# Recurrent stage: single VectorE tiles in the steps in place of blocks, and the deviations' turning one step later

## The diff under test

Four tiles of norm statistics, four of scaling, four of the front mixing (xx) and eight of the feed-forward mixing (ffn_mix) were put out as blocks of two or four tiles, all eight mixing tiles of the back in one step. Now each tile is a unit of its own, with a cost on VectorE, and a step takes such units only up to 1.75 in all (stats 0.65, rsqrt 0.4, scale 0.55, xx and ffn_mix 1.1). The lags behind them change by one or two steps. Of the group's operations, the last four stand one step later: turning of the deviations 13 to 14, spreading 14 to 15, scaling and gating 15 to 16. The instructions are the same in number and kind.

```diff
@@ -533,15 +533,17 @@
 SLOTS = 12
 READ_LAG = 8
 AHEAD, MOST = 3, 8.0
-COSTS = {"split": 0.0, "stats": 0.0, "rsqrt": 0.0, "turn": 0.6, "ffn_mix": 0.0, "xx": 0.0, "lora": 3.4, "rank": 3.4, "decay": 0.9,
+COSTS = {"split": 0.0, "stats": 0.0, "rsqrt": 0.0, "scale": 0.0, "turn": 0.6, "ffn_mix": 0.0, "xx": 0.0, "lora": 3.4, "rank": 3.4, "decay": 0.9,
          "mix": 0.9, "gemm": 3.4}
+VECTOR_COSTS, VECTOR_MOST = {"stats": 0.65, "rsqrt": 0.4, "scale": 0.55, "xx": 1.1, "ffn_mix": 1.1}, 1.75
 GROUP_STEPS = 10
 TAKE_Y, COEF, ADD_Y, CENTRE, VAR, RSTD, TURN_R, SPREAD_R, SCALE_Y, GATE_Y = range(GROUP_STEPS)
-GROUP_AT = (1, 5, 5, 8, 10, 10, 13, 14, 15, 15)
+GROUP_AT = (1, 5, 5, 8, 10, 10, 14, 15, 16, 16)
 
 
 def norm_units(where, item):
-    return ([(where, item, "stats", 0), (where, item, "stats", 2)] + [(where, item, "rsqrt", n) for n in range(3)])
+    return ([(where, item, "stats", m) for m in range(LT)] + [(where, item, "rsqrt", n) for n in range(2)]
+            + [(where, item, "scale", m) for m in range(LT)])
 
 
 def turn_units(where, item):
@@ -556,9 +558,17 @@
     return [("mix", item, f, c) for c in range(CT)]
 
 
+def xx_units(item):
+    return [("xx", item, c) for c in range(CT)]
+
+
+def ffn_units(item, w):
+    return [("ffn_mix", item, w, c) for c in range(CT)]
+
+
 def front_units(item):
 
-    return (turn_units("front", item) + [("xx", item), ("lora", item, 0), ("lora", item, 1)]
+    return (turn_units("front", item) + xx_units(item) + [("lora", item, 0), ("lora", item, 1)]
             + mix_units(item, DECAY) + mix_units(item, KEY) + [("rank", item)] + mix_units(item, VALUE)
             + [("decay", item, c) for c in range(CT)] + gemm_units(item, W_K) + mix_units(item, RECEPT)
             + gemm_units(item, W_V) + mix_units(item, GATE) + gemm_units(item, W_R) + gemm_units(item, W_G))
@@ -567,7 +577,7 @@
 def back_units(item):
 
     return (gemm_units(item, W_O) + norm_units("back", item) + turn_units("back", item)
-            + [("ffn_mix", item, W_FK), ("ffn_mix", item, W_FR)]
+            + ffn_units(item, W_FK) + ffn_units(item, W_FR)
             + gemm_units(item, W_FK) + gemm_units(item, W_FR) + gemm_units(item, W_FV))
 
 
@@ -578,7 +588,7 @@
 
     kind, item = unit[0], unit[1]
     if kind in ("front", "back") and unit[2] == "turn" and unit[3] == 0:
-        needs = [((kind, item, "rsqrt", 2), 4)]
+        needs = [((kind, item, "scale", LAST), 3)]
         if kind == "front":
             needs.append((("gemm", item - 3, W_FV, LAST), 0))
         else:
@@ -588,16 +598,16 @@
         return [(("gemm", item - 3, W_FR, LAST), 2), (("gemm", item - 1, W_R, LAST), 2)]
     if unit[2:] == ("rsqrt", 1):
         return [((kind, item, "rsqrt", 0), 1)]
-    if kind == "front" and unit[2:] == ("rsqrt", 2):
+    if kind == "front" and unit[2:] == ("scale", 0):
         return [((kind, item, "rsqrt", 1), 1)]
-    if kind == "back" and unit[2:] == ("rsqrt", 2):
+    if kind == "back" and unit[2:] == ("scale", 0):
         return [(("gemm", item + 2, W_R, LAST), 0), ((kind, item, "rsqrt", 1), 1)]
     if kind == "xx":
-        return [(("front", item, "turn", LAST), 1)]
+        return [(("front", item, "turn", unit[2]), 2)]
     if kind == "ffn_mix":
         return [(("back", item, "turn", LAST), 1), (("gemm", item + 2, W_G, LAST), 0)]
     if kind == "lora":
-        return [(("xx", item), 4)]
+        return [(("xx", item, LAST), 3)]
     if kind == "mix" and unit[2] == DECAY:
         return [(("lora", item, 1), 1)]
     if kind == "rank":
@@ -608,13 +618,18 @@
         return {W_K: [(("mix", item, KEY, LAST), 4)], W_V: [(("mix", item, VALUE, LAST), 4)],
                 W_R: [(("mix", item, RECEPT, LAST), 4), (("gemm", item - 2, W_O, LAST), 0)],
                 W_G: [(("mix", item, GATE, LAST), 4)], W_O: [(("group", item, LAST, GATE_Y), 3)],
-                W_FK: [(("ffn_mix", item, W_FK), 5)], W_FR: [(("ffn_mix", item, W_FR), 5)],
+                W_FK: [(("ffn_mix", item, W_FK, LAST), 3)], W_FR: [(("ffn_mix", item, W_FR, LAST), 3)],
                 W_FV: [(("gemm", item, W_FK, LAST), 4)]}[unit[2]]
     return []
 
 
 def cost(unit):
     return COSTS[unit[0] if unit[0] in COSTS else unit[2]]
+
+
+def vector_cost(unit):
+
+    return VECTOR_COSTS.get(unit[0] if unit[0] in COSTS else unit[2], 0.0)
 
 
 class Order:
@@ -685,13 +700,16 @@
                     self.put(split, T)
             self.group_steps(T)
             budget = min(budget + max(left, 0.0) / max(NREC - AHEAD - n, 1), MOST)
+            vector = 0.0
             while True:
                 ready = [s for s in streams if s and self.ready(s[0], T, streams)]
+                ready = [s for s in ready if not vector or vector + vector_cost(s[0]) <= VECTOR_MOST]
                 ready = [s for s in ready if not cost(s[0])] or (ready if budget > 0 else [])
                 if not ready:
                     break
                 unit = ready[0].pop(0)
                 budget -= cost(unit)
+                vector += vector_cost(unit)
                 left -= cost(unit)
                 self.put(unit, T)
             self.reads(T)
@@ -754,9 +772,11 @@
                 self.count("high_ready", *e[1:])
                 self.count("low_ready", *e[1:])
             elif kind == "rsqrt":
-                self.count(("norm_variance", "norm_rstd", "norm_scaled")[e[3]], *e[:2])
-            elif kind in ("ffn_mix", "xx"):
-                self.count("mix_ready", *e)
+                self.count(("norm_variance", "norm_rstd")[e[3]], *e[:2])
+            elif kind == "scale" and e[3] == LAST:
+                self.count("norm_scaled", *e[:2])
+            elif kind in ("ffn_mix", "xx") and e[-1] == LAST:
+                self.count("mix_ready", *e[:-1])
             if kind in ("gemm", "mix", "lora", "rank", "decay", "turn") or kind == "group" and e[3] in (COEF, CENTRE, VAR, TURN_R, SPREAD_R):
                 self.tile[e] = len(self.tiles)
                 self.tiles.append(e)
@@ -1124,55 +1144,57 @@
                     dve_.tensor_tensor(tb[:, :], bank[5 + counts.tile[tile] % 3], tb[:, :], ALU.mult).then_inc(sem["ring_dve"], 1)
 
             def norm_stats(e):
-                where, item, _, first = e
+                where, item, _, m = e
                 x = xw if where == "back" else xn
-                for m in (first, first + 1):
-                    if where == "back":
-                        dve_.wait_ge(sem["ring_dve"], counts("ring_dve", "gemm", item, W_O, m))
-                    elif m == 0:
-                        dve_.wait_ge(sem["front_loaded"], 16 * (item + 1))
-                    chain.step(dve_.bn_stats(stats[:, m, :], x[:, m, :]))
-
-            def norm_rsqrt(e):
-                where, item, _, n = e
+                if where == "back":
+                    dve_.wait_ge(sem["ring_dve"], counts("ring_dve", "gemm", item, W_O, m))
+                elif m == 0:
+                    dve_.wait_ge(sem["front_loaded"], 16 * (item + 1))
+                chain.step(dve_.bn_stats(stats[:, m, :], x[:, m, :]))
+
+            def norm_variance(e):
+                chain.settle()
+                for m in range(LT):
+                    aggregated = dve_.bn_aggr(mv[:, m, :], stats[:, m, :])
+                aggregated.then_inc(sem["norm_variance"], 1)
+
+            def norm_scale(e):
+                where, item, _, m = e
                 x = xw if where == "back" else xn
-                if n == 0:
-                    chain.settle()
-                    for m in range(LT):
-                        aggregated = dve_.bn_aggr(mv[:, m, :], stats[:, m, :])
-                    aggregated.then_inc(sem["norm_variance"], 1)
-                elif n == 2:
+                if m == 0:
                     dve_.wait_ge(sem["norm_rstd"], counts("norm_rstd", where, item))
                     if where == "back" and item + 2 < ITEMS:
                         dve_.wait_ge(sem["ring_mm"], counts("ring_mm", "gemm", item + 2, W_R, CT - 1))
-                    for m in range(LT):
-                        scaled = dve_.tensor_scalar(xn[:, m, :], x[:, m, :], mv[:, m, 0:1], nstd[:, 1, m:m + 1], ALU.subtract, ALU.mult)
+                scaled = dve_.tensor_scalar(xn[:, m, :], x[:, m, :], mv[:, m, 0:1], nstd[:, 1, m:m + 1], ALU.subtract, ALU.mult)
+                if m == LAST:
                     scaled.then_inc(sem["norm_scaled"], 1)
 
             def ffn_mix(e):
-                item, w = e[1:]
+                item, w, c = e[1:]
                 v, dst = (V_FK, xf[0]) if w == W_FK else (V_FR, xf[1])
-                dve_.wait_ge(sem["ring_mm"], counts("ring_mm", "back", item, "turn", CT - 1))
-                if item + 2 < ITEMS:
-                    dve_.wait_ge(sem["ring_mm"], counts("ring_mm", "gemm", item + 2, W_G, CT - 1))
-                for c in range(CT):
-                    dve_.wait_ge(sem["sx_ready"], counts("sx_ready", "back", item, "turn", c))
-                    mixed = dve_.scalar_tensor_tensor(dst[:, c, :], sx[:, c, :], vector(item, v, c),
```

(46 more changed lines are left out.)

## What the kernel has to compute

```python
def _forward(x, state, ...):
    xa = _ln(x, ln1_w, ln1_b)
    sx = jnp.concatenate([state[:, i0 + 1][:, None], xa[:, :-1]], axis=1) - xa
    xxx = xa + sx * maa_x
    t = jnp.tanh(xxx @ maa_w1).reshape(B, L, 5, -1)
    m = jnp.einsum('blfd,fdc->blfc', t, maa_w2)
    mw, mk, mv, mr, mg = (m[:, :, j] for j in range(5))
    xw = xa + sx * (maa_w + mw)          # and xk, xv, xr, xg in the same way
    ...
    w = time_decay + jnp.tanh(xw @ decay_w1) @ decay_w2
    w = jnp.exp(-jnp.exp(w)).reshape(B, L, H, S)
    r, k, v = (xr @ Wr.T), (xk @ Wk.T), (xv @ Wv.T)
    g = jax.nn.silu(xg @ Wg.T)
    def step(s, inp):
        k_l, v_l, w_l, r_l = inp
        a = k_l[..., :, None] * v_l[..., None, :]
        out = jnp.einsum('bhs,bhst->bht', r_l, faaaa * a + s)
        s_new = a + w_l[..., None] * s
        return (s_new, out)
    seq = tuple((z.transpose(1, 0, 2, 3) for z in (k, v, w, r)))
    _, outs = jax.lax.scan(step, s0, seq)
    y = outs.transpose(1, 0, 2, 3)
    gm = jnp.mean(y, axis=-1, keepdims=True)
    gv = jnp.mean((y - gm) ** 2, axis=-1, keepdims=True)
    y = ((y - gm) * jax.lax.rsqrt(gv + EPS)).reshape(B, L, C) * gn_w + gn_b
    x = x + y * g @ Wo.T
    xc = _ln(x, ln2_w, ln2_b)
    sxc = jnp.concatenate([state[:, i0][:, None], xc[:, :-1]], axis=1) - xc
    xk2 = xc + sxc * fmaa_k
    xr2 = xc + sxc * fmaa_r
    rr = jax.nn.sigmoid(xr2 @ fWr.T)
    kk = jnp.square(jax.nn.relu(xk2 @ fWk.T))
    return x + rr * (kk @ fWv.T)
```

## Where the time went without the edit

| what | before |
|---|---|
| time, median of 3 (lowest to highest) | 4519.09 us (4514.76 to 4521.05) |
| the profiled execution, its time and span | 4518.37 us, 4516.6 us |
| granted clock, mean over the span | 0.914 |
| TensorE busy | 3837.0 us, 85% |
| VectorE busy | 2782.5 us, 62% |
| GpSimd busy | 1876.8 us, 42% |
| ScalarE busy | 1468.5 us, 33% |

### Its profile

The page is one execution under the profiler, slowest core; times in us unless marked ns, Lnnn a source line. Parts: engine busy times, 40 slices in busy tenths (PEclk is TensorE's granted clock), DMA queues, the critical chain, the costliest instruction groups (busy, mean ns, idle before and its releaser), DMA issues. The chain is left out here.

```text
span 4516.6 us, 45281 instructions
## 1 busy us (share of the span) xinstructions
PE 3837.0 (85%) x15488; PEld 1838.0 (41%) x15488; DVE 2782.5 (62%) x4013; ACT 1468.5 (33%) x3068; POOL 1876.8 (42%) x1503
## 2 busy tenths in 40 slices
PE   6988889578888979888888976669999999889988
PEld 3544545233333333333333332234544544544543
DVE  4776868358886777677787778515703821840660
ACT  5675858112211211121111211114612720731550
POOL 1020110249877768687777777613102202201310
PEclk9999999788898979989898977779999999999999
DMA  5041240110011110101111110133113213212311
GB/s 140 10 91 38 62 77 5 67 47 36 21 38 56 56 66 28 64 22 46 47 47 56 38 56 19 38 144 99 47 61 110 57 52 116 58 58 82 82 46 37
DMA packets 89637, 261.58 MB, mean 58 GB/s; under 512 B 14272, under 2 KB 37696, under 8 KB 72512
## 3 DMA queue, kind: packets, MB, share of 16 engines
q1 hardware_dynamic: 68960, 211.72, 14.7%
q0 software_dynamic: 18432, 37.77, 3.6%
q10 hardware_dynamic: 2016, 9.19, 0.5%
HBM read 208.83 MB, written 49.81 MB: 57 GB/s over the span
## 5 line engine op out<-in xcount | busy, mean ns | idle before, releaser
L1365 POOL TENSOR_TENSOR rw_S<-rw_S,rw_recept 128x512 f32<-128x512 f32 x512 | 727.1, 1434 | 355.5 <-DVE rw_S L1110 314.0
L1110 DVE TENSOR_TENSOR_SCAN rw_S<-rw_decay,rw_s,rw_kv 128x512 f32<-128x512 f32 x512 | 831.3, 1647 | 9.1
L1034 PE MATMUL psum<-rw_xf,rw_w 128*128 128x512 f32 x1280 | 609.3, 626 | 6.5 <-DVE rw_xf L1160 4.7
L482 ACT ACTIVATE l_p<-l_nz,l_nmax 128x512 f32<-128x512 f32 x512 | 365.8, 717 | 67.0 <-DVE l_nmax L425 65.5
L1865 ACT ACTIVATE l_p<-l_nz,l_nmax 128x1024 f32<-128x1024 f32 x256 | 294.5, 1150 | 263.1 <-DVE l_nmax L1785 253.1
L1034 PEld LDWEIGHTS psum<-rw_xf,rw_w 128*128 128x128 f32 x1280 | 246.9, 200 | 320.5 <-issue 306.0
L303 PE MATMUL psum<-ident,l_p 128*128 128x128 f32 x2048 | 322.7, 282 | 48.0 <-ACT l_pT L471 44.2
L1104 DVE TENSOR_TENSOR rw_kv<-psum,rw_key 128x1024 f32<-128x1024 f32 x256 | 312.3, 1220 | 66.9 <-PE psum L958 57.6
L1643 PE MATMUL psum<-ident,l_p 128*128 128x128 f32 x2048 | 318.1, 287 | 40.6 <-ACT l_wv L1855 15.7
L1900 POOL TENSOR_TENSOR l_parts<-l_part,l_parts 128x512 fp32r<-128x512 f32 x48 | 60.7, 1265 | 685.4 <-ACT l_parts L1848 685.4
L958 PE MATMUL psum<-rw_value_parts,rw_pick 32*128 32x512 f32 x1024 | 211.4, 495 | 150.8 <-DVE rw_kv L1104 145.9
(11 more groups left out here) (198 smaller groups left out, 6194.8 us busy)
## 6 DMA issues: line engine op xcount, KB each, us to landing
rw_w<-in_rw_w SPq DMA_DIRECT2D x64, 1024.0 KB, 4.8
l_stack<-k_parts POOLq DMA_DIRECT2D x192, 128.0 KB, 2.6
k_parts<-l_parts SPq DMA_DIRECT2D x32, 512.0 KB, 2.8
l_part<-in_l_m SPq DMA_DIRECT2D x32, 512.0 KB, 3.3
l_qs<-q_parts SPq DMA_DIRECT2D x96, 128.0 KB, 4.5
l_stack<-q_parts POOLq DMA_DIRECT2D x192, 64.0 KB, 2.4
rw_xf<-x_scratch SPq DMA_DIRECT2D x8, 1024.0 KB, 6.9
rw_x<-x_scratch SPq DMA_DIRECT2D x8, 1024.0 KB, 4.8
```

What stands on the lines that cost most here:

```text
L482: act_.activation(pr[:, N % (3 * LT), :], nz[:, N % 3, :], ACT.Exp, scale=-1.0, bias=nmax[:, n:n + 1], accum_out=den[:, n:n + 1]).then_inc ...
L1034: mm = pe_.matmul(ps, weight[:, k, m * P:(m + 1) * P], x[:, k, :], start=k == 0, stop=k == CT - 1)
L1110: dve_.tensor_tensor_scan(S[:, T % SLOTS, 1:L + 1], side["decay"][:, g, :], kvb[:, T % 2, :], s0[:, item % B, g, j:j + 1], ALU.mult, ALU.a ...
L1365: pool_.tensor_tensor(S[:, T % SLOTS, 0:L], S[:, T % SLOTS, 0:L], sides[item % 2]["recept"][:, g, :], ALU.mult).then_inc(sem["rS_ready"], 1)
```

## Timing with the edit

Run time went down by 1.1%.

| what | before | after |
|---|---|---|
| median (lowest to highest) | 4518.21 us (4514.76 to 4521.05) | 4467.42 us (4466.02 to 4469.20) |
| span of the profiled execution | 4516.6 us | 4466.6 us |
| first to last scan of the recurrence | 1923.2 us | 1872.4 us |

The ratio is 0.9889, with a 95% interval of 0.9874 to 0.9904: 50.8 us less. The third row is taken from the starts of the first and of the 512th scan of VectorE. It falls by 50.8 us too, so that the whole gain lies inside the recurrent stage.

The account below looks back on a forecast made before the run. The prediction took TensorE to set the pace in the recurrent stage, losing time in two large holes. It summed 4519 - 45 - 45 = 4429 us, put 4440 us because tiles now also hold up other scans, range 4370 to 4515 us.

Parts of the forecast that it names:

- two terms of 45 us each: Recurrent stage: 45 us off for blocks made single tiles, 45 us off for turning the deviations one step later.
- two kinds of holes: TensorE idle in the recurrent stage: 145.9 us before spreads (VectorE's rw_kv), 157.3 us before turning the deviations (GpSimd's power).
- The step on the blocks: Recurrent stage: TensorE runs dry behind VectorE's blocks, about half of 145.9 us; single 1.1 us tiles save 45 us.
- The step on the deviations: Recurrent stage: turning one step later could remove 96 of 157.3 us waiting for GpSimd's power; about half, 45 us, taken.
- The clock: Recurrent stage: shorter holes may raise the granted clock of 0.87; nothing at the centre, up to 20 us at the low end.
- The rival of a bunched end: Item's end: longer chain bunches products and starves TensorE, 15 us for each of eight items, 4549 us; chance of slower 0.12.

## Looking back

### Why the prediction was right in direction and range and wrong in its parts

The kernel became 50.8 us faster (4518.21 to 4467.42 us); the forecast was 79 us faster, 4440 us, with a range of 4370 to 4515 us. The direction and the range held. The two terms of 45 us each did not. The range was 145 us wide, and would have held with the later turning alone (4481.54 us), so that its holding says nothing for the term on the blocks. Part of what that term should have given came from a lag that the forecast had not priced, and that is luck.

**Where the stage is bound.** The forecast said that TensorE sets the pace and loses time in two kinds of holes. That held, and more sharply than it was put. In steps 16 to 44 of an item TensorE is busy all the time once its one hole there is closed. This is the window of these steps in the fifth item of the changed kernel; the first number behind the comma is TensorE's busy time, the eighth column the clock, which is full:

```profile
1961.72:2065.45 103.73, 103.73 (x336) 41.57 (x334) 76.54 (x74) 22.36 (x48) 80.70 (x52) 1.00 0.13 44
```

A shorter wait for VectorE has nothing to give there. The rest of the 64 steps hold the other holes: the item's first steps, those around the feed-forward mixing, and the last two. The forecast's 3.9 us a step was taken from about 2,010 us; from the first to the last scan it is 1923.2 us, 3.8 us a step, which changes nothing in its argument.

**The main cause of the outcome.** The time that the runs could take apart was won where a product came to stand in a place in which TensorE had been idle. Two such places were found. First, the hole of step 18: 3.05 us of waiting for GpSimd's power (its reciprocal square root of the variance). With the turning one step later and nothing else changed the kernel took 4481.54 us, 34 us less. The third to the sixth item became 5.3 us shorter each, where the hole and the slower products behind it had cost 5.8 us. Second, the start of the feed-forward products behind their mixing. With two steps taken off this lag as well and all tiles left in blocks the kernel took 4440.58 us, another 41 us less, nearly all of it behind step 44. The change contains both, and gives 27 us of the second back, from 4440.58 to 4467.42 us, by cutting the mixing and the norms into single tiles with their other lags.

**The step on the blocks failed.** It said that a block makes VectorE late, that TensorE runs dry behind it, and that single tiles so save 45 us. The wait that should have fallen, TensorE's for VectorE's product before the spreads, rose from 145.9 to 199.7 us. Much of the rise came with the later turning, which alone took it to 226.4 us; beside it the single tiles took 27 us off, but without it they left the wait at 153.2 us. And in the changed kernel a new hole of this kind stands near an item's sixth step, where a spread waits while VectorE puts single tiles of the front mixing between its scans:

```profile
1926.55 1.22 PE L978 MATMUL psum<-rw_value_parts,rw_pick 32*128 32x512 f32 x4 [6.82 <-DVE rw_kv L1124]
```

Lifting the limit in the changed kernel did cost 17 us (4484.9 us), which looks like the forecast; but with the limit lifted and the mixing block one step later it took 4433.49 us, 34 us below the changed kernel. So at the feed-forward mixing the cost was not that the tiles stood in a block, but where the block and the products behind it stood. In step 45 a block stands behind both scans of a pair, ahead of the product for the next pair, and the next spread waits for it: a hole of 12.13 us, with 24 feed-forward products queued behind that spread whose own mixing was done before it. In step 46 it stands between the two scans, the spread is out already, the products of the feed-forward follow directly, and the hole is 6.43 us. With eight single tiles in eight steps the stretch of steps 44 to 56 is shorter (38.6 us in place of 47.2), but part of this is only that products left it. Those that need the last tile start 17.5 us after TensorE's last work of the step before, where the block with the short lag needs 7.3 us. They bunch behind: steps 56 to 64 take 47.0 in place of 41.7 us. With the feed-forward mixing whole and the norms and front mixing still single the kernel took 4442.19 us: 25 us of the loss are the feed-forward tiles'. Where the block stood one step earlier, cutting it did help, by 10 us (4484.9 to 4474.42 us). Whether single tiles at another place, or two to a step, would do better than a well placed block was not run.

What the forecast had overlooked stands in the diff: the lag of the feed-forward products behind their mixing went from 5 to 3 steps. The forecast has no term for it, and on blocks it was worth 41 us. The other lags of the diff, of the turning, the front mixing and the rank products, were not run apart.

**The step on the deviations was over-sized.** 45 us were taken off, 34 us were measured with the turning later alone, and in the changed kernel, with the turning put back (4484.43 us), it was worth 17 us. Its mechanism was right: the wait fell from 157.3 to 49.7 us. But 80 of these 108 us came back as waits before the spreads (145.9 to 226.4 us). The forecast halved the term for this, and needed to take more. The reason is that the waits at the start of an item and around step 47 are not the turning's own. Around step 47 VectorE is in its mixing block and GpSimd behind it; whatever comes next on TensorE waits, be it the turning (12.79 us) or the spread (12.65 us). Of the turning's three holes in such an item only that of step 18 had ready work behind it. With the turning two steps later the kernel took 4464.13 us, as little as with the whole change; but the third to the sixth item take no less than with one step (248.9 and 249.0 us), and the further 17 us lie in the first two and the last two items, where the cause stays open.

**The parts overlap.** The later turning alone gives 34 us and the single tiles alone 31 us (4484.43 us), both together 51. Part of it is the hole of step 18, which both close: with the single tiles alone, other products moved into it. The rest of the 31 us was not taken apart.

**The clock should have had a term.** The forecast counted nothing for it at its centre and up to 20 us at the low end. TensorE's clock stood at 1.2 GHz (0.50) from 1994.9 us, in the hole of step 18, for 6.8 us, and the eight products behind took 6.48 in place of 3.70 us: the hole of 3.05 us cost another 2.8 us. The same at the feed-forward block, in the windows of before, of the changed kernel, and of the kernel with blocks, late turning and the short lag, in this order; the eighth column is the clock:

```profile
2100.70:2121.20 20.50, 8.02 (x19) 4.71 (x20) 19.26 (x17) 1.08 (x2) 17.78 (x10) 0.50 0.00 0
```

```profile
2074.30:2091.40 17.10, 8.39 (x29) 3.82 (x30) 16.99 (x15) 1.95 (x5) 17.10 (x9) 0.51 0.00 0
```

```profile
2058.00:2071.60 13.60, 6.28 (x11) 2.52 (x8) 12.43 (x12) 0.00 (x0) 13.60 (x7) 0.50 0.00 0
```

The shorter the idle time at the block, the shorter the slow stretch: 20.5, 17.1 and 13.6 us. Over items three to six it adds up to 56.3 us of an item at the lower clock before, 49.3 us after, 39.1 us with blocks and the short lag. The Trainium skill, "TensorE: Matmul & The Clock Gate", section "Part 1: The HAM clock gate", says that the clock has these two states and that the lower one comes with idleness; this trace agrees, 0.50 in the hole of 12.79 us and 1.00 in the 103.73 us above without one. An estimate from the trace, TensorE's idle time plus half of its busy time at the lower clock, gives 50.2 us of an item before, 44.6 after and 38.6 with blocks and the short lag, differences of 5.6 and 11.6 us where these items became 7.9 and 12.1 us shorter. The estimate does not fit everywhere: for the single tiles alone it gives 2.8 us where 5.4 were measured, and this was not explained.

**The rival of a bunched end happened, smaller.** The forecast's way to the other side was that an item's chain of units gets longer and its products bunch at the item's end, 15 us an item, 4549 us in all. The chain did get longer (the feed-forward products begin at step 53 in place of 51), no product was left for the item's second-last step, and steps 56 to 64 took 5.3 us of an item more against 8.6 us less in steps 44 to 56. At the second-last step the limit does not hold, since what is left is put out there at once: the four scaling tiles of a front norm are still a block ahead of a spread, and TensorE waits 6.58 us there, 7.49 us before the change.

### What to carry to other kernels

In an in-order schedule, look for the places where the bound engine has no ready work, and ask of each wait what stands behind it in the queue. In these runs a wait of 3.05 us with ready products behind it was worth its whole length and the slow clock after it, and 80 of 108 us of waits in front of other waits came back. The Trainium skill, "Perfetto Trace Analysis", section "Identifying the Most-Contended Engine", with "Optimization Strategy" behind it, advises to find the gaps on the engine that sets the pace and what blocks it; in the runs here the place of a gap in the period decided what it was worth, and not the sum of the gaps by releaser. A change that cuts blocks also moves what follows them, so price the lags in its diff before the blocks, and test the two apart.

### What was not expected of the hardware

GpSimd's power on 128x32 elements takes 5.4 to 6.4 us in the traces (mean 5674 ns before), four times its product on 128x512 (mean 1434 ns). In the mixing of two SBUF operands a tile of the kernel before takes 736 ns at best and 1743 ns at worst. The two readings of that line are before (in blocks) and after (single), the numbers being shortest, median and longest:

```profile
L1160 DVE SCALAR_TENSOR_TENSOR rw_xf<-rw_sx,rw_vec,rw_xa x64: 736/742/1743, 1330.1 to 2956.3; 128x512 f32<-128x512 f32 x64
```

```profile
L1180 DVE SCALAR_TENSOR_TENSOR rw_xf<-rw_sx,rw_vec,rw_xa x64: 720/1102/1685, 1331.6 to 2905.2; 128x512 f32<-128x512 f32 x64
```

The Trainium skill, "SBUF — State Buffer", section "SBUF: two separate sides", says that a VectorE operation with two SBUF inputs and a GpSimd operation that reads SBUF exclude each other for the whole instruction. The trace of before agrees in part. Of the 64 tiles, all 30 above 1000 ns ran in part beside an operation of GpSimd on 128x512, and of the 33 below 800 ns none did; but 20 of these 33 ran wholly while GpSimd's power ran, one behind the other, and were not held up by it. No run here took GpSimd's work away, so the cause of the longer tiles is argued and not shown. The mean of the 64 tiles did not change, 1130 and 1131 ns, whether in blocks or single.
